# Dense work of the two SAGE layers moved inside their edge walks, one block of nodes a step

## The chip, the cores and the metric

The kernel runs on one core of a Trainium2 chip. The metric is the device time of one execution in microseconds, the median of the runs. One further execution was recorded by the hardware profiler; durations below come from that one.

## The reference, cut to what matters

A graph of 12,500 nodes with 128 features and 200,000 edges, sorted by destination, goes through four layers, each followed by a residual sum and a LayerNorm over features. The first layer is itself two SAGE convolutions:

```python
def _sage_conv(x, src, dst, W_l, b, W_r, num_nodes):
    aggr = _mean_aggregate(x, src, dst, num_nodes)   # mean over incoming edges of x[src]
    return aggr @ W_l + b + x @ W_r

x = jax.nn.relu(_sage_conv(node_fts, src, dst, W1_l, b1, W1_r, n))
x = jax.nn.relu(_sage_conv(x, src, dst, W2_l, b2, W2_r, n))
...
x = _layernorm(x + _L0_gnn_ref(...))       # the two SAGE convolutions
x = _layernorm(x + _L1_gnn_ref(...))       # GIN
x = _layernorm(x + _L2_gnn_ref(...))       # edge convolution with a maximum
x = _layernorm(x + _L3_gnn_ref(...))       # attention
```

The second SAGE convolution gathers rows of the first one's output at the source of every edge, and GIN gathers rows of the normed result. So a walk over the edges may not begin before the last row that it may gather has been written to DRAM.

## The kernel before, in words

Nodes lie in 98 blocks of 128 (one node per partition), edges in 196 chunks of 1024 (8 columns of 128). There are five passes over the edges, called walks: SAGE1, SAGE2, GIN, EDGE and GAT. In a walk GpSimd issues eight indirect DMAs for each chunk (`gather_chunk`, L443), which bring the source rows into a ring of four chunks. SyncE tells TensorE when a chunk is there (`announce`).

Because edges are sorted by destination, a walk of the kind summed here goes through 295 steps, each of which is a pair of one chunk and one block; from one step to the next either the chunk or the block advances by one. In a step VectorE makes a one-hot matrix of the chunk's destinations within the block (`one_hot`, L1000), TensorE multiplies it with the chunk's rows (`step`, eight products at L533, which show as 16 records), and VectorE adds the PSUM result to the block's row of `acc` (`add_step`, L1012). The next one-hot matrix is made before the last sum is added. The ring slot of a chunk may be filled again when its last step is done.

Block b can receive nothing more after step b + 195. The walk has 196 chunks, so from step 196 on (`CHUNKS`) one block after another is certain to be complete, whatever the data.

In the SAGE1 walk the first 189 steps are written out as straight code, because a sort of all edges for the last layer is cut into 171 stages, one of which follows each of the steps 18 to 188 on VectorE, with copies on ScalarE. All other steps stand in hardware loops.

Between walks there is dense work, in 49 groups of two blocks. For SAGE, `mean` (L1166, L1167) lays the block's own rows and its mean side by side in `work`, TensorE turns them (L536), ScalarE copies them back from PSUM (L742), TensorE adds the bias and multiplies with the two weight matrices (L533). For layer 1, ScalarE applies the Relu (L759) and stores the group to `h1_rows` (L753). GpSimd waits for all 49 stores before it gathers for SAGE2. Meanwhile SyncE loads all of `h1_rows` back into `Y` for the second layer's own rows (L298). For layer 2, VectorE adds the Relu to `X` (L1278) and takes statistics (L1094, L1098, L1100); after the last group one square root over all blocks (L737), one reciprocal, and then 14 lots of 7 blocks are normed in two passes (L1117, L1121) and stored to `x1_rows` by ScalarE (L821). GpSimd waits for the 14 stores before it gathers for GIN.

Names used later: `fed`, `turned`, `copied`, `mixed`, `used` and `stored` are semaphores that pass a group along this path; `key`, `first_node` and `inv` are tables in SBUF.

Of the kernel before, what the change touches and what calls it, by code (L numbers as in the profile page):

```python
# [61 lines left out]
WRITTEN_STEPS = 3 * -(-(FIRST_SORT_STEP + SORT_STAGES) // 3)  # L62
# [5 lines left out]
assert SORT_ROWS * SORT_COLS == EDGES and 1 << SORT_BITS == P * SORT_COLS and WRITTEN_STEPS < STEPS - 3  # L68
# [51 lines left out]
def gnn(nc, A, out):  # L120
# [4 lines left out]
    with ExitStack() as ctx:  # L125
# [107 lines left out]
        def as_chunks(v):  # L233
# [5 lines left out]
            dve_chain act_chain pool_turn degrees_ready starts_ready starts_out h1_loaded first_words first_idx_ready words_loaded words_ready sorted_samples  # L239
            col_out cols_out sqrt_in sqrt_out settled normed x1_out gin_ready rows_turned rows_copied scanned  # L240
# [55 lines left out]
        def _(sp):  # L296
# [50 lines left out]
            sp.wait_ge(stored["sage1"], 16 * GROUPS)  # L347
            load(Yn[:, :, :], h1_rows.rearrange("(b p) f -> p b f", p=P), "h1_loaded")
# [74 lines left out]
            store_lots(HALF, DVE_LOTS, "normed", LOTS)  # L423
# [12 lines left out]
        def _(pool):  # L436
# [94 lines left out]
        def _(pe):  # L531
# [12 lines left out]
            def walk(q, between=None):  # L544
# [19 lines left out]
                start = 0  # L564
                if between:
                    for k in range(1, WRITTEN_STEPS + 1):
                        step(k, k % 3)
                        between(k)
                    start = WRITTEN_STEPS // 3
                with pe.Fori(0, BLOCKS - start) as i:  # L570
                    for n in (1, 2, 3):
                        step(3 * i + (3 * start + n), n % 3)

            def dense(n, turn_of, mix_of):
# [5 lines left out]
                def last(g, half):  # L580
                    if n in ("sage2", "gin1"):
# [8 lines left out]
            def turn_sage(n):  # L590
                def f(g, half):
                    pe.wait_ge(fed[n], g + 1)
                    o = bank(TURN_BANK, half)
                    for i in range(2 * G):
                        last = turn(o[:, i * P:(i + 1) * P], fed_b[:, half, i, :])
                    last.then_inc(turned[n], 1)
                return f

            def mix_sage(n, layer):
                def f(g, half):  # L600
# [905 lines left out]
```

## Time and profile before

| | us |
|---|---|
| median of 3 runs | 11495.36 |
| lowest and highest run | 11489.2, 11572.54 |
| the profiled execution, device time | 11491.31 |
| the profiled execution, span of the core | 11489.6 |
| GpSimd busy in the span | 7838.6 |
| TensorE matmul busy | 5241.0 |
| VectorE busy | 4155.5 |
| ScalarE busy | 1852.7 |

The span is the part of the execution that the trace covers. GpSimd's busy time is nearly all in L443. The gathers of the five walks follow one another, and between two walks GpSimd stands still. These pauses are therefore where the rest of the kernel shows in the time.

### The profile page before, as it was taken

The numbers are of one execution on the slowest core, as the hardware profiler recorded it, in microseconds if no ns is written. First come the engines' busy times: TensorE is split into PE (matmuls) and PEld (weight loads), VectorE is DVE, ScalarE is ACT, GpSimd is POOL, SyncE is SP. The second block draws the span as 40 slices with busy tenths as digits, with TensorE's granted clock in tenths as the row PEclk, the third lists the DMA queues.
The fourth block names the chain that finished last, engine by engine and source line by source line (L and its number), as shares of the span: only waits on it lengthen the run. The fifth ranks groups of instructions, "written<-read, shape, count | busy, mean of one in ns | idle before, by whom it ended". The sixth has DMA issues, their size and how long they took to land. (4 is left out here: it accounts for less than half of the span.)

```text
span 11489.6 us, 121348 instructions
## 1 busy us (share of the span) xinstructions
PE 5241.0 (46%) x25191; PEld 4732.7 (41%) x25192; DVE 4155.5 (36%) x6326; ACT 1852.7 (16%) x4153; POOL 7838.6 (68%) x7979
## 2 busy tenths in 40 slices
PE   4444445844444464444444483333333225544442
PEld 4444444644444453444444252222222224444442
DVE  4555322122222243222222532222222266666666
ACT  0111000100000000000000212222222124444443
POOL 7777776277777736777777007777777747777776
PEclk7667666566666686666666655555555566666666
DMA  4222221222222212222222004444444342222222
GB/s 91 54 54 54 56 53 48 58 53 53 53 53 53 53 27 66 53 53 53 53 53 52 0 24 112 115 115 118 115 115 118 98 79 54 54 54 54 54 54 51
DMA packets 787649, 740.57 MB, mean 64 GB/s; under 512 B 354228, under 2 KB 631532, under 8 KB 787148
## 3 DMA queue, kind: packets, MB, share of 16 engines
q0 software_dynamic: 254016, 522.34, 18.7%
q1 hardware_dynamic: 467122, 174.14, 6.3%
q10 hardware_dynamic: 66432, 43.11, 1.2%
q8 instruction: 41, 0.67, 0.0%
q14 instruction: 38, 0.31, 0.0%
HBM read 601.97 MB, written 137.01 MB: 64 GB/s over the span
## 5 line engine op out<-in xcount | busy, mean ns | idle before, releaser
L533 PE MATMUL ps<-ring,onehot 128*128 x18880 | 3736.9, 382 | 4116.6 <-SPq L307 3039.1
L533 PEld LDWEIGHTS ps<-ring,onehot 128*128 128x128 f32 x18880 | 3529.9, 290 | 4323.3 <-issue 4323.3
L443 POOL DMA_INDIRECT ring<-z_rows,idx_ring x1568 | 1742.4, 1111 | 1056.4 <-DMA z_rows<-acc 578.8
L443 POOL DMA_INDIRECT ring<-h_rows,idx_ring x1568 | 1479.5, 944 | 724.0 <-issue 477.3
L443 POOL DMA_INDIRECT ring<-x_rows,idx_ring x1568 | 1479.4, 943 | 665.7 <-issue 477.6
L443 POOL DMA_INDIRECT ring<-wh_rows,idx_ring x1568 | 1480.7, 944 | 599.5 <-issue 472.7
L443 POOL DMA_INDIRECT ring<-in_x,idx_ring x1568 | 1484.1, 946 | 479.0 <-issue 476.4
L1000 DVE SCALAR_TENSOR_TENSOR onehot<-key,first_node,ps 128x1024 f32<-128x1024 f32 x1180 | 1509.0, 1279 | 796.6 <-issue 770.0
L1012 DVE TENSOR_TENSOR acc<-acc,ps 128x129 f32 x1180 | 337.9, 286 | 3448.1 <-PE ps L533 3447.5
L1369 DVE TENSOR_TENSOR_SCAN work<-onehot,work 128x1024 f32<-128x1024 bf16 x195 | 458.5, 2351 | 1752.7 <-ACT onehot L865 1752.7
L536 PE MATMUL ps<-ident,ring 128*128 128x128 f32 x1568 | 385.9, 428 | 1520.2 <-SPq L307 1520.2
L536 PEld LDWEIGHTS ps<-ident,ring 128*128 128x128 f32 x1568 | 307.5, 224 | 1590.9 <-SPq L307 1576.7
L742 ACT COPY work<-ps 128x256 f32<-128x256 f32 (+1 forms) x245 | 112.0, 457 | 4974.4 <-PE ps L536 4937.1
L909 ACT ACTIVATE onehot<-onehot,work 128x128 f32<-128x128 f32 x2360 | 721.4, 388 | 9.7
L536 PE MATMUL ps<-ident,work 128*128 128x128 f32 x2352 | 553.3, 394 | 295.9 <-DVE work L1111 167.1
L865 ACT COPY onehot<-ps 128x1024 f32<-128x1024 f32 x196 | 395.4, 2018 | 1667.5 <-PE ps L536 1667.5
L536 PEld LDWEIGHTS ps<-ident,work 128*128 128x128 f32 x2352 | 456.7, 213 | 341.5 <-DVE work L1111 168.7
L1056 DVE TENSOR_TENSOR work<-onehot,ps 128x1024 f32<-128x1024 f32 x295 | 360.3, 1221 | 70.1 <-DVE onehot L1000 70.1
L1061 DVE TENSOR_REDUCE work<-work 128x8 f32<-128x1024 f32 x295 | 357.6, 1212 | 0.1
L806 ACT COPY ps<-Y 128x1024 f32<-128x1024 f32 x157 | 162.5, 1035 | 803.5 <-DVE Y L1224 478.1
L906 ACT ACTIVATE work<-work 128x8 f32<-128x8 f32 x295 | 61.5, 208 | 1116.7 <-DVE work L1065 1116.7
L1063 DVE TENSOR_TENSOR work<-work,ring 128x8 f32<-128x8 f32 x295 | 51.0, 173 | 475.7 <-SPq L307 424.3
(158 smaller groups left out, 3107.9 us busy)
## 6 DMA issues: line engine op xcount, KB each, us to landing
max_rows<-ring SPq DMA_DIRECT2D x196, 512.0 KB, 4.8
onehot<-starts_dram SPq DMA_DIRECT2D x196, 256.0 KB, 3.7
ring<-in_x,idx_ring POOLq DMA_INDIRECT x1568
ring<-h_rows,idx_ring POOLq DMA_INDIRECT x1568
ring<-x_rows,idx_ring POOLq DMA_INDIRECT x1568
ring<-z_rows,idx_ring POOLq DMA_INDIRECT x1568
ring<-wh_rows,idx_ring POOLq DMA_INDIRECT x1568
idx_ring<-in_src SPq DMA_DIRECT2D x784, 4.0 KB, 1.6
```

The lines of the kernel that those rows point to most:

```text
L443: pool.indirect_dma_start(ring[:, r * J + j, 0:cols], None, table[q], bass.IndirectOffsetOnAxis(idx_ring[:, r, j:j + 1], 0)).then_inc(gath ...
L533: return nc.tensor.matmul(o, lhsT, rhs, start=start, stop=stop)
L536: return nc.tensor.transpose(o, a, ident[:, :])
L742: nc.scalar.copy(turned_b[:, half, 0:width, :].rearrange("p q n -> p (q n)"), ps[:, TURN_BANK + half, 0:width * P]).then_inc(copied[n], 1)
L806: nc.scalar.copy(halves(sort_ps, stage)[:, :, 1, :], halves(tile, stage)[:, :, 1, :]).then_inc(S["sort_in"], 1)
L865: nc.scalar.copy(rowsT[:, r % 2, :].rearrange("f (p j) -> f j p", j=J), ps[:, 2 * (r % 2):2 * (r % 2) + 2, :].rearrange("f a (j p) -> f (a ...
L909: last = nc.scalar.mul(at, at, score[:, n % 3, j:j + 1])
L1000: return c, v.scalar_tensor_tensor(out=onehot[:, buf, :, :], in0=wide(key[:, ds(c * J, J)], P), scalar=first_node[:, ds(block_of(k, c), 1) ...
L1012: v.tensor_tensor(to, to, ps[:, buf, 0:D + 1], ALU.add).then_inc(S["acc_done"], 1)
L1056: up(v.tensor_tensor(products, onehot[:, buf, :, :], ps[:, P_BANK + buf, 0:P].unsqueeze(1).to_broadcast([P, J, P]), ALU.mult))
L1061: link(v.tensor_reduce(score[:, buf, :], products, mybir.AxisListType.X, ALU.add))
L1369: v.tensor_tensor_scan(out=maxT[:, a, :], data0=starts_b[:, a, :], data1=rowsT[:, a, :], initial=-BIG if first else maxT[:, 1 - a, J * P - ...
```

## The change

The dense stages of both SAGE layers disappear as stages. From step 196 of the walk on, each step k carries one block b = k - 196: TensorE turns block b and mixes block b - 1 after the step's products (`sage_steps`). In the SAGE1 walk VectorE makes the block's reciprocal of the degree after each sum, ScalarE makes the mean, copies the turned block, applies the Relu of the block before it into `Yn` and stores it to `h1_rows` (64 KB a store). The second layer turns its own rows straight out of `Yn`, which is the part of `Y` that the load from DRAM used to fill, and this load is gone. In the SAGE2 walk ScalarE makes the mean and copies the turned block; VectorE adds block b - 2 to `X` and takes its statistics, ScalarE takes its root, VectorE norms block b - 3 in one instruction, and ScalarE stores it to `x1_rows`.

To carry this, steps 1 to 294 of the SAGE1 walk are written out now, and in the SAGE2 walk steps 196 to 294; the loop stands for the first 195. The small product of the last layer's weights and VectorE's other constants move from behind the SAGE1 walk to step 190 inside it. GpSimd waits for 98 stores in place of 49 and of 14.

```diff
+CONSTS_STEP = FIRST_SORT_STEP + SORT_STAGES + 1
+WRITTEN_FROM = {SAGE1: 1, SAGE2: 3 * ((CHUNKS - 1) // 3) + 1}
...
-            sp.wait_ge(stored["sage1"], 16 * GROUPS)
-            load(Yn[:, :, :], h1_rows.rearrange("(b p) f -> p b f", p=P), "h1_loaded")
             feed_gathers(SAGE2)
...
             gathers(SAGE1)
-            pool.wait_ge(stored["sage1"], 16 * GROUPS)
+            pool.wait_ge(stored["sage1"], 16 * BLOCKS)
             gathers(SAGE2)
-            pool.wait_ge(S["x1_out"], 16 * LOTS)
+            pool.wait_ge(stored["sage2"], 16 * BLOCKS)
...
+            def turn_sage(n, own, b):
+                pe.wait_ge(fed[n], b + 1)
+                o = bank(TURN_BANK, b % 2)
+                turn(o[:, 0:P], fed_b[:, b % 2, 0, :])
+                turn(o[:, P:2 * P], own[:, b, :]).then_inc(turned[n], 1)
+
+            def mix_sage(n, layer, b):
+                pe.wait_ge(copied[n], b + 1)
+                if n == "sage2" and b >= 2:
+                    pe.wait_ge(used[n], b - 1)
+                at = bank(MIX_BANK, b % 2)[:, 0:D]
+                mm(at, ones[0:1, :], sage_bias[0:1, layer, :], stop=False)
+                mm(at, turned_b[:, b % 2, 0, :], wts[f"l{layer + 1}"][:, :], start=False, stop=False)
+                mm(at, turned_b[:, b % 2, 1, :], wts[f"r{layer + 1}"][:, :], start=False).then_inc(mixed[n], 1)
...
+                    b = k - CHUNKS
+                    if 0 <= b < BLOCKS:
+                        turn_sage(n, own, b)
+                    if 1 <= b <= BLOCKS:
+                        mix_sage(n, layer, b - 1)
...
+            for b in range(BLOCKS + 3):
+                if b < BLOCKS:
+                    act.wait_ge(S["acc_done"], (STEPS + 1) + b + CHUNKS + 1)
+                    mean_block("sage2", b)
+                    copy_block("sage2", b)
+                if 2 <= b < BLOCKS + 2:
+                    sage2_root(b - 2)
+                if 3 <= b:
+                    sage2_store(b - 3)
...
+                b = k - CHUNKS
+                if 0 <= b < BLOCKS:
+                    dve.wait_ge(S["acc_done"], k + 1)
+                    link(v.tensor_scalar(inv[:, b:b + 1], acc[:, b, D:D + 1], 1.0, None, ALU.max))
+                    v.reciprocal(inv[:, b:b + 1], inv[:, b:b + 1]).then_inc(S["inv_ready"], 1)
...
+            def sage2_norm(b):
+                at = X[:, b, :]
+                dve.wait_ge(S["root_ready"], b + 1)
+                link(v.reciprocal(rstd[:, b:b + 1], rstd[:, b:b + 1]))
+                v.tensor_scalar(at, at, mv[:, b, 0:1], rstd[:, b:b + 1], ALU.subtract, ALU.mult).then_inc(S["normed"], 1)
+
+            def sage2_steps(k):
+                b = k - CHUNKS
+                if 3 <= b:
+                    sage2_norm(b - 3)
+                if 2 <= b:
+                    sage2_out(b - 2)
```

How the instructions stand on VectorE behind the SAGE2 walk before the change: the last sum of the walk, then the dense stage from its first group on.

```order
L1012 TENSOR_TENSOR acc<-acc,ps 128x129
L1166 COPY work<-Y 128x256
L1167 TENSOR_TENSOR work<-acc,inv 128x256
L1166 COPY work<-Y 128x256
L1167 TENSOR_TENSOR work<-acc,inv 128x256
L1166 COPY work<-Y 128x256
L1167 TENSOR_TENSOR work<-acc,inv 128x256
L1278 SCALAR_TENSOR_TENSOR X<-ps,X 128x256
L1094 BN_STATS lstat<-X 128x6 x2
L1098 BN_AGGR lmv<-lstat 128x2 x2
L1100 COPY mv<-lmv 128x4
```

And on VectorE in one step of the last third of the SAGE2 walk after it, from one one-hot matrix to the next:

```order
L1029 SCALAR_TENSOR_TENSOR onehot<-key,first_node,ps 128x1024
L1041 ISA
L1041 TENSOR_TENSOR acc<-acc,ps 128x129
L1315 RECIPROCAL rstd<-rstd 128x1
L1316 TENSOR_SCALAR X<-X,mv,rstd 128x128
L1305 SCALAR_TENSOR_TENSOR X<-ps,X 128x128
L1308 BN_STATS lstat<-X 128x6
L1309 BN_AGGR mv<-lstat 128x2
L1310 TENSOR_SCALAR rstd<-mv 128x1
L1021 TENSOR_LOAD chunk_at
L1021 ISA x2
L1029 ISA x2
```

Six instructions of three different blocks now stand between the sum of a step and the next one-hot matrix; the means and the copy of the own rows are gone from VectorE.

On TensorE in the same step after the change, from the last of the step's eight products to the first of the next step (`ident` is the identity of a turn, `Y` holds the second layer's own rows):

```order
L532 MATMUL ps<-ring,onehot 128x129
L535 MATMUL ps<-ident,work 128x128
L535 MATMUL ps<-ident,Y 128x128
L532 MATMUL ps<-sage_bias,ones 128x128
L532 MATMUL ps<-w_l,work 128x128
L532 MATMUL ps<-w_r,work 128x128
L548 TENSOR_LOAD chunk_at
L548 ISA x2
L549 REGISTER_ALU
L532 REGISTER_ALU
L532 ISA
```

Before the change nothing stood between the steps' products there; two turns and three products of a dense block are in between now.

## Rows read from the trace of the kernel before

**Rows 1.** Page, busy time of each engine over the span.

```profile
PE 5241.0 (46%) x25191; PEld 4732.7 (41%) x25192; DVE 4155.5 (36%) x6326; ACT 1852.7 (16%) x4153; POOL 7838.6 (68%) x7979
```

**Rows 2.** Waits: engine line waited for: us in total, times, longest us.

```profile
POOL ring L443 <- issue: 2381.5, 7814, 0.3
POOL ring L443 <- DMA h_rows<-acc: 246.4, 1, 246.4
POOL ring L443 <- DMA x_rows<-X: 188.1, 1, 188.1
```

**Rows 3.** Gathers of three walks: ns min/median/max, first and last start.

```profile
L443 POOL DMA_INDIRECT ring<-in_x,idx_ring x1568: 940/944/3754, 2.8 to 1963.5; - x196
L443 POOL DMA_INDIRECT ring<-h_rows,idx_ring x1568: 940/944/957, 2210.9 to 4167.0; - x196
L443 POOL DMA_INDIRECT ring<-x_rows,idx_ring x1568: 938/944/957, 4356.0 to 6312.0; - x196
```

**Rows 4.** Timeline, SAGE1 walk's end and stage behind it: start, us, engine.

```profile
1963.49 0.94 POOL L443 DMA_INDIRECT ring<-in_x,idx_ring  x1 [0.31 <-issue]
...
1967.22 5.22 PE L533 MATMUL ps<-ring,onehot 128*128 x32 [5.33 <-SPq L307]
...
1973.42 2.05 PE L533 MATMUL ps<-ring,onehot 128*128 x16 [0.97 <-DVE onehot L1000]
...
2208.36 0.39 ACT L759 ACTIVATE acc<-ps 128x256 f32<-128x256 f32 x1 [3.26 <-PE ps L533]
...
2210.85 0.95 POOL L443 DMA_INDIRECT ring<-h_rows,idx_ring  x1 [246.42 <-DMA h_rows<-acc]
```

**Rows 5.** Timeline, turns of one group at each seam and the next group's.

```profile
1997.37 1.06 PE L536 MATMUL ps<-ident,work 128*128 128x128 f32 x4
...
2001.97 1.06 PE L536 MATMUL ps<-ident,work 128*128 128x128 f32 x4
...
4186.55 0.66 PE L536 MATMUL ps<-ident,work 128*128 128x128 f32 x4
...
4189.16 0.65 PE L536 MATMUL ps<-ident,work 128*128 128x128 f32 x4
```

**Rows 6.** Timeline, steps of the SAGE2 walk, TensorE.

```profile
2242.91 2.05 PE L533 MATMUL ps<-ring,onehot 128*128 x16 [0.97 <-DVE onehot L1000]
...
3900.28 6.33 PE L533 MATMUL ps<-ring,onehot 128*128 x32 [6.20 <-SPq L307]
...
3910.19 3.81 PE L533 MATMUL ps<-ring,onehot 128*128 x16 [3.58 <-SPq L307]
...
4170.53 6.04 PE L533 MATMUL ps<-ring,onehot 128*128 x32 [4.40 <-SPq L307]
```

**Rows 7.** Windows: PE, PEld, DVE, ACT, POOL busy, clock, DMA share, GB/s.

```profile
1962.00:2210.00 248.00, 234.23 (x838) 184.45 (x838) 42.58 (x122) 47.51 (x98) 1.89 (x2) 0.53 0.10 28
4170.00:4360.00 190.00, 138.38 (x832) 107.38 (x832) 130.40 (x427) 30.19 (x51) 3.05 (x4) 0.89 0.11 35
1610.00:1910.00 300.00, 143.45 (x720) 136.84 (x721) 68.71 (x90) 0.00 (x0) 226.62 (x241) 0.65 0.21 53
```

**Rows 8.** Groups of 4170 to 4358 us: busy, mean ns.

```profile
L1094 DVE BATCH_NORM_STATS2 lstat<-X 128x6 f32 x92 | 22.4, 285 | 6.7
L1278 DVE SCALAR_TENSOR_TENSOR X<-ps,X 128x256 f32 x46 | 19.4, 422 | 15.6 <-PE ps L533 15.6
L1098 DVE BATCH_NORM_AGGREGATE lmv<-lstat 128x2 f32<-128x6 f32 x98 | 12.1, 165 | 7.1 <-DVE lstat L1094 0.2
```

**Rows 9.** Groups of the span: norming, copies, one-hot matrices, sums.

```profile
L1111 DVE TENSOR_SCALAR X<-X,mv,rstd x184 | 55.0, 342 | 0.0
L742 ACT COPY work<-ps 128x256 f32<-128x256 f32 (+1 forms) x245 | 112.0, 457 | 4974.4 <-PE ps L536 4937.1
L1000 DVE SCALAR_TENSOR_TENSOR onehot<-key,first_node,ps 128x1024 f32<-128x1024 f32 x1180 | 1509.0, 1279 | 796.6 <-issue 770.0
L1012 DVE TENSOR_TENSOR acc<-acc,ps 128x129 f32 x1180 | 337.9, 286 | 3448.1 <-PE ps L533 3447.5
```

**Rows 10.** Timeline, gathers beside two VectorE instructions.

```profile
8007.15 2.35 DVE L1369 TENSOR_TENSOR_SCAN work<-onehot,work 128x1024 f32<-128x1024 bf16 x1 [8.99 <-ACT onehot L865]
8007.96 2.30 POOL L443 DMA_INDIRECT ring<-z_rows,idx_ring  x1 [0.30 <-issue]
...
24.34 1.27 POOL L443 DMA_INDIRECT ring<-in_x,idx_ring  x1 [0.30 <-issue]
24.51 0.98 DVE L1203 CAST key<-Y 128x1568 int16<-128x1568 int32 x1 [4.11 <-DMA Y<-in_dst_before]
```

More of the change, by code:

```diff
@@ L563, in walk @@
                 step(0, 0)
[L564 to L572, printed above, removed]
+                written = WRITTEN_FROM[q] if between else STEPS
+                if written > 1:
+                    with pe.Fori(0, (written - 1) // 3) as i:
+                        for n in (1, 2, 3):
+                            step(3 * i + n, n % 3)
+                for k in range(written, STEPS):
+                    step(k, k % 3)
+                    between(k)
             def dense(n, turn_of, mix_of):
@@ L588, in bank, with sage_steps, f @@
                 return ps[:, which + half, :]
[L590 to L600, printed above, removed]
-                    pe.wait_ge(copied[n], g + 1)
-                    o = bank(MIX_BANK, half)
-                    for i in range(G):
-                        at = o[:, i * D:(i + 1) * D]
-                        mm(at, ones[0:1, :], sage_bias[0:1, layer, :], stop=False)
-                        mm(at, turned_b[:, half, i, :], wts[f"l{layer + 1}"][:, :], start=False, stop=False)
-                        last = mm(at, turned_b[:, half, G + i, :], wts[f"r{layer + 1}"][:, :], start=False)
-                    last.then_inc(mixed[n], 1)
+            def turn_sage(n, own, b):
[11 more added lines that the diff above has]
+                mm(at, turned_b[:, b % 2, 1, :], wts[f"r{layer + 1}"][:, :], start=False).then_inc(mixed[n], 1)
+            def sage_steps(n, layer, own):
+                def f(k):
+                    b = k - CHUNKS
[3 more added lines that the diff above has]
+                        mix_sage(n, layer, b - 1)
                 return f
@@ L666, in _ @@
             mm(ps[:, SIDE_BANK, 2 * P:2 * P + BLOCKS], ones[:, :], deg[:, :]).then_inc(S["counted_mm"], 1)
-            dense("sage1", turn_sage("sage1"), mix_sage("sage1", 0))
-            walk(SAGE2)
-            dense("sage2", turn_sage("sage2"), mix_sage("sage2", 1))
+            walk(SAGE2, sage_steps("sage2", 1, Yn))
             walk(GIN)
@@ L1163, in feed @@
                 return f
-            def mean(g, half, other):
-                v.tensor_copy(fed_b[:, half, G:2 * G, :], other[:, ds(g * G, G), :])
-                return v.tensor_tensor(fed_b[:, half, 0:G, :], acc[:, ds(g * G, G), 0:D],
-                                       wide(inv[:, ds(g * G, G)], D), ALU.mult)
             def x_group(g):
@@ L1272, in _, with sage2_out @@
             link(v.tensor_scalar(last_i[:, :], scan_b[:, :], 0.0, None, ALU.max))
[L1273 to L1288 removed]
+            dve.wait_ge(fed["sage1"], BLOCKS)
+            def sage2_out(b):
+                at = X[:, b, :]
+                dve.wait_ge(mixed["sage2"], b + 1)
+                v.scalar_tensor_tensor(out=at, in0=ps[:, MIX_BANK + b % 2, 0:D], scalar=0.0, in1=at,
+                                       op0=ALU.max, op1=ALU.add).then_inc(used["sage2"], 1)
+                dve.wait_ge(used["sage2"], b + 1)
+                link(v.bn_stats(lstat[:, b % LOT, :], at))
+                link(v.bn_aggr(mv[:, b, :], lstat[:, b % LOT, :]))
+                v.tensor_scalar(rstd[:, b:b + 1], mv[:, b, 1:2], LN_EPS, None, ALU.add).then_inc(S["var_ready"], 1)
+            def sage2_norm(b):
+                at = X[:, b, :]
+                dve.wait_ge(S["root_ready"], b + 1)
[7 more added lines that the diff above has]
+                    sage2_out(b - 2)
+            walk(SAGE2, sage2_steps)
+            for b in range(STEPS - CHUNKS, BLOCKS + 3):
+                sage2_steps(b + CHUNKS) if b < BLOCKS + 2 else sage2_norm(b - 3)
             walk(GIN)
```

117 lines of the change are left out of this document (59 added, 58 removed).

## The prediction

> **What bounds the kernel now.** I read the page's busy times first, then the waits of the busiest engine, then its work walk by walk, and last the timelines at the two seams that the change touches. GpSimd has the most work, 7838.6 of 11489.6 us [rows 1], all but little of it gathers. Inside a walk it never stops: in the SAGE2 walk 1568 gathers start from 2210.9 to 4167.0, one each 1.248 us (1956.1 / 1567), 0.94 of work and 0.30 between two [rows 3, 4]. So a chunk takes 9.98 us, and the kernel's time is that of its five walks plus GpSimd's pauses between them. Two pauses belong to this change: 246.4 us until the last store of `h1_rows`, and 188.1 us until the last store of `x1_rows` [rows 2]. They are the whole prize: 434.5 us, less what must still follow a walk's last gather.
>
> **Seam one.** The last gather ends at 1963.49 + 0.94 = 1964.43. TensorE starts on its chunk at 1967.22, 2.8 later, with three steps left (292, 293, 294), which end at 1973.42 + 2.05 = 1975.47: 8.2 us [rows 4]. Behind them nothing of the dense stage is left but what rides on these steps: turns of blocks 96 and 97, mixes of 95, 96 and 97. A group of two blocks, four turns and six products, takes 2001.97 - 1997.37 = 4.60 us at the lower clock and 4189.16 - 4186.55 = 2.61 at nearly the full one [rows 5]; so a block is 1.3 to 2.3 us. Two turns and three mixes are about 2.7 blocks, 3.5 to 6.2; I take 5.5, nearer the low clock, as the walk's own mean is 0.65 [rows 7]. From the last Relu's start to GpSimd's first gather it is 2210.85 - 2208.36 = 2.5, store included [rows 4]. New pause: 2.8 + 8.2 + 5.5 + 2.5 = 19.0. **Gain 246.4 - 19.0 = 227.4 us.** If all three steps ran at the low clock, 3.81 each against 2.05 [rows 6], the steps would take 11.4 and the dense part 6.2, a pause of 22.9; all fast, 6.2 and 3.5, it is 15.0. The gain is 223 to 231.
>
> **Seam two.** The last gather ends near 4167.9 [rows 3], TensorE starts at 4170.53 [rows 6], 2.6 later. The three steps and the dense part are as above, 8.2 + 5.5. Then the last block goes through VectorE and ScalarE alone: sum with Relu 0.42 at most, statistics 0.29 and 0.17 [rows 8], norming 0.34 [rows 9], and three one-column instructions whose price I bound by these, 0.1 to 0.3 each; with handovers 2 to 3, I take 2.6. The store I take at 2.1 (Relu's end, 2208.75, to 2210.85 [rows 4]). Sum 2.6 + 8.2 + 5.5 + 2.6 + 2.1 = 21.0. **Gain 188.1 - 21.0 = 167.1 us**, 162 to 172 by the same bounds.
>
> **What now lies inside the walk.** Work removed from between the walks isn't free if it makes a step longer than the gathers. The last 98 steps share the time of some 65 chunks, 295 steps on 1956 us, 6.63 us a step. TensorE: a step's products 3.81 us at the low clock [rows 6], plus a block's 2.3, makes 6.1; at the full clock 2.05 + 1.3 = 3.4. It fits at either clock, by 0.5 us at the lower. Two steps on one chunk are 12.2 against 9.98, but the next chunk has only one, and four ring slots let TensorE fall behind by three chunks before GpSimd sees it. VectorE: one-hot 1.28 and sum 0.29 [rows 9], and in SAGE2 0.42 + 0.29 + 0.17 + 0.34 and two columns of at most 0.3, 3.1 in all; its load of `chunk_at` and handovers add perhaps 1.5. ScalarE: a copy of 0.46 [rows 9], a mean and a Relu or root no longer than that. All hide under the gathers; the cover for them is GpSimd's 6.63 us a step, and if it failed TensorE's queue would be the first to show.
>
> Waits added: TensorE stands at `fed` of block b behind step k's products, but what it waits for (sum of step k - 1, reciprocal, mean, about 0.3 + 0.3 + 0.3 + 0.4) began when step k - 1's products ended and runs under those of step k. The mixes take what was turned a step earlier. VectorE waits for the mix of block b - 2, queued behind step k - 1; the one-hot matrix of k + 1 stands behind that wait, and TensorE needs it only after step k's products. In this order each handover has a step's time. The 98 stores of 64 KB are 6.4 MB in 650 us, 10 GB/s on top of 53 [rows 7]; they go through ScalarE's queue, not GpSimd's. The load of `Yn` began only when GpSimd was released and delayed nothing, so its removal is worth nothing. Clearing `acc` and the degree work hide as before under the next walk's first chunk. Written-out code: SAGE1, 189 steps of it, ran 1963.5 - 2.8 = 1960.7 us against 1956.1 for the looped walk [rows 3]; that bounds its price to 4.6 us a walk, and single long gathers of up to 3.75 account for most of it, so I take nothing.
>
> **The gather beside VectorE.** A gather beside the scan of the edge walk takes 2.30 us in place of 0.94, and ends 0.76 after the scan does; one beside a cast 1.27 [rows 10]. So some VectorE work on SBUF holds GpSimd up, and GpSimd has no slack in a walk. The change puts 98 norming instructions of 0.34 us into the SAGE2 walk, beside gathers. If a gather needs what VectorE holds at one moment of its 1.25 us, that moment falls into a norming with chance 0.34 / 1.25 and then waits half of it, 0.17: 98 x 0.17 x 0.34 / 1.25 = 4.5 us. The bound below is 0, if this form doesn't hold it; above, every one hits whole, 98 x 0.34 = 33, and with two one-column instructions a step in either walk, at 0.15 each, another 4 x 98 x 0.15 = 59: 92 us. I take 5, since in the rows even the scan, which is seven times as long, costs only 1.36. The Trainium skill (SBUF — State Buffer, Who interferes with whom) counts `tensor_scalar` from SBUF to SBUF among the operations that can take the ports shared with GpSimd for the whole instruction; by that rule each of them could cost up to its full length, the 92 us case.
>
> **Sum.** 227.4 + 167.1 - 5 = 389.5. From the span 11489.6: 11100.1; device time is 1.7 more than the span, 11101.8. The profiled run lies 4.1 under the median of the runs shown; with half of that added I forecast a median of **11104 us**. Own range of this case 11092 to 11130.
>
> **Rivals.**
> - *TensorE becomes the bound in the last third.* For: 6.1 of 6.63 us at the low clock, where one exposed handover of 0.5 us and another of 0.6 make 7.2. Then 98 x (7.2 - 6.63) = 56 us a walk, 112 in two: 11216. Against: the granted clock rises where TensorE is busy in longer stretches, 0.89 in stage two; but it was 0.53 in stage one, with TensorE busy for 234 of 248 us [rows 7], so I can't exclude it. Chance 0.07; its milder forms begin at 11120.
> - *VectorE holds the gathers up* by more than a few us: 46 to 92 us, 11145 to 11191. For: rows 10, and no slack. Against: short instructions. Chance 0.12.
> - *The chain runs one link a step, slower than before.* If the new waits close a circle, so that products, sum, reciprocal, mean, turn, copy and mix follow one another in each step, a SAGE1 step is 3.81 + 0.29 + 0.3 + 0.4 + 0.6 + 0.46 + 1.7 and six handovers of 0.1, 8.2 us; in SAGE2 the output, statistics and one-hot matrix come behind, 0.42 + 0.29 + 0.17 + 0.15 + 1.28 and 0.5, 11.0. Cost 98 x (8.2 - 6.63) + 98 x (11.0 - 6.63) = 582, less 394 gained: 188 slower, 11680. It decides from a mean step of 6.63 + 394 / 196 = 8.6 us on. The place is the wait of `mix_sage` on `used` and of `sage2_out` on `mixed`. Against: each is one or two blocks behind. Chance 0.04.
> - *The pause stays*, in part: some wait still holds the next walk until long after the last step, say half of both pauses, 11300; all of it, 11490. Against: the order of instructions has no other work behind the walk. Chance 0.04.
>
> The forecast has 0.73. The range goes to both milder rivals and leaves the far ones out: 11088 to 11175. About 1% (115 us) is what runs of this kernel tell from no change. Faster by over 1%, below 11380: 0.94; within 1%: 0.02; slower by over 1%: 0.04.
>
> **What the changed profile would show.** Right: GpSimd's wait for `h_rows` near 19 us and for `x_rows` near 21; first gather of SAGE2 near 1983, of GIN near 3966; gathers of median 944 ns with hardly more than 0.3 between them. Seam terms wrong: other waits, with the same 1956 us a walk. Held gathers: SAGE2's gathers over 1 us, beside the norming line. TensorE bound: waits of GpSimd for TensorE in the last 650 us of a walk, and a longer pause, since its arrears come due there. The circle: TensorE waiting for ScalarE or VectorE in each step. What would make the forecast wrong most easily is the 0.5 us between TensorE's step and the gathers' pace.

## The result and the profile after

The changed kernel takes **11087.35 us**, median of 4 runs (11085.26 to 11089.12), against 11492.41 of the kernel before on the same chip (4 runs): ratio 0.9631, 95% interval 0.959 to 0.9673. The forecast was 11104, with a range from 11088: the measured time lies 16.7 us under the forecast and 0.65 under the range. Runs of the kernel before fall into two groups 84 us apart, which the last experiments trace to one stage, and the ratio counts the one of its four runs that is of the upper group (the ratio of the medians is 0.9648).

The profiled execution took 11089.12 us, its span is 11086.8, so the span is 402.8 us shorter where I had summed 389.5. GpSimd's waits, the rows that answer to [rows 2] (engine, line, waited for: us in total, times, longest):

```profile
POOL ring L442 <- DMA z_rows<-acc: 576.4, 1, 576.4
...
POOL ring L442 <- DMA x_rows<-X: 17.9, 1, 17.9
...
POOL ring L442 <- DMA h_rows<-Y: 15.6, 1, 15.6
```

And its gathers, to be held against [rows 3] (count: ns min/median/max, first and last start):

```profile
L442 POOL DMA_INDIRECT ring<-in_x,idx_ring x1568: 940/944/3582, 2.7 to 1965.3; - x196
L442 POOL DMA_INDIRECT ring<-h_rows,idx_ring x1568: 938/944/997, 1981.8 to 3937.8; - x196
L442 POOL DMA_INDIRECT ring<-x_rows,idx_ring x1568: 940/944/961, 3956.7 to 5912.7; - x196
```

The pauses fell by 246.4 - 15.6 = 230.8 and 188.1 - 17.9 = 170.2 us. The SAGE2 walk is as long as before, 1956.0, and no gather in it took over 997 ns. SAGE1's last gather starts 1.8 later (1965.3 for 1963.5), and stretches that the change doesn't touch gave 2.4 (pause for `z_rows`, 578.8 before) and 1.9 (the EDGE walk).

Seam one in the timeline (start, us, engine, line, operation; idle before):

```profile
1965.25 0.94 POOL L442 DMA_INDIRECT ring<-in_x,idx_ring  x1 [0.30 <-issue]
...
1969.04 3.43 PE L532 MATMUL ps<-ring,onehot 128*128 x16 [2.89 <-SPq L308]
...
1972.32 0.27 PE L535 MATMUL ps<-ident,work 128*128 128x128 f32 x1
...
1972.63 0.48 PE L532 MATMUL ps<-sage_bias,ones 1*128 1x128 f32 x2
...
1973.04 0.49 PE L532 MATMUL ps<-w_l,work 128*128 128x128 f32 x2
...
1973.37 0.39 PE L532 MATMUL ps<-w_r,work 128*128 128x128 f32 x2
...
1973.59 1.95 PE L532 MATMUL ps<-ring,onehot 128*128 x16
...
1976.65 1.95 PE L532 MATMUL ps<-ring,onehot 128*128 x16
...
1979.69 0.28 ACT L772 ACTIVATE Y<-ps 128x128 f32<-128x128 f32 x1 [2.57 <-PE ps L532]
...
1981.79 0.94 POOL L442 DMA_INDIRECT ring<-h_rows,idx_ring  x1 [15.60 <-DMA h_rows<-Y]
```

Read downwards it is the forecast's chain with four measured terms: last gather's end (1966.19) to TensorE's start 2.85; steps 3.43 + 1.95 + 1.95 = 7.33; the rest up to the last Relu, that is dense work, 1979.69 - 1969.04 - 7.33 = 3.32; Relu's start to the first gather 2.10. Together 15.6. Only the first step, after 2.89 us of idle time, is slow; a dense block takes 1.3 us (1972.32 to 1973.59), the full-clock value, and the granted clock is 0.58 from 1969.0 to 1972.5 us and 1.00 from there to 1980.

Seam two ends in the part that VectorE and ScalarE do alone:

```profile
3941.42 3.69 PE L532 MATMUL ps<-ring,onehot 128*128 x16 [2.48 <-SPq L308]
...
3953.00 0.28 DVE L1305 SCALAR_TENSOR_TENSOR X<-ps,X 128x128 f32<-128x128 f32 x1
...
3954.49 0.35 DVE L1316 TENSOR_SCALAR X<-X,mv,rstd 128x128 f32<-128x128 f32 x1
3956.70 0.94 POOL L442 DMA_INDIRECT ring<-x_rows,idx_ring  x1 [17.95 <-DMA x_rows<-X]
```

Landing 2.7 (from 3938.74), steps 3.69 + 1.95 + 2.05 = 7.7, dense 3.9, sum to norm 1.84, store 1.86.

The last thirds of both walks in windows, as in [rows 7] (PE, PEld, DVE, ACT, POOL busy, clock, DMA share, GB/s):

```profile
1300.00:1960.00 660.00, 420.25 (x2336) 376.62 (x2336) 185.42 (x388) 98.89 (x282) 499.02 (x529) 0.73 0.25 63
3300.00:3930.00 630.00, 412.17 (x2250) 369.21 (x2250) 272.12 (x745) 78.33 (x281) 476.39 (x505) 0.72 0.25 63
```

TensorE works 64 to 65% of the time there, where the kernel before had 48% and a clock of 0.65 [rows 7].

### The profile page after: what moved, and what is told of

It is laid out like the page before. It is cut to its first block and busy times, and to the rows that moved or that the text cites. A ratio compares the mean times of both kernels' runs of the same rounds, so it can differ in the third digit from the quotient of the medians.

```text
span 11086.8 us, 120220 instructions
## 1 busy us (share of the span) xinstructions
PE 5120.4 (46%) x25191; PEld 4630.8 (42%) x25192; DVE 4170.0 (38%) x6588; ACT 1960.0 (18%) x4593; POOL 7839.2 (71%) x7979
## 5 line engine op out<-in xcount | busy, mean ns | idle before, releaser
L532 PE MATMUL ps<-ring,onehot 128*128 x18880 | 3699.8, 378 | 3858.8 <-SPq L308 2762.3
L532 PEld LDWEIGHTS ps<-ring,onehot 128*128 128x128 f32 x18880 | 3488.2, 286 | 4057.4 <-issue 4057.3
L442 POOL DMA_INDIRECT ring<-x_rows,idx_ring x1568 | 1479.4, 944 | 495.5 <-issue 477.6
L442 POOL DMA_INDIRECT ring<-h_rows,idx_ring x1568 | 1479.4, 943 | 493.2 <-issue 477.3
L535 PEld LDWEIGHTS ps<-ident,work 128*128 128x128 f32 x2156 | 427.7, 215 | 322.9 <-DVE work L1140 169.1
L745 ACT COPY work<-ps 128x256 f32<-128x256 f32 x147 | 54.7, 372 | 2110.9 <-PE ps L535 2071.9
L763 ACT ACTIVATE work<-acc,inv 128x128 f32<-128x128 f32 x196 | 78.7, 401 | 1443.8 <-DVE acc L1041 1347.1
```

Source lines behind the costliest of these rows:

```text
L442: pool.indirect_dma_start(ring[:, r * J + j, 0:cols], None, table[q], bass.IndirectOffsetOnAxis(idx_ring[:, r, j:j + 1], 0)).then_inc(gath ...
L532: return nc.tensor.matmul(o, lhsT, rhs, start=start, stop=stop)
L535: return nc.tensor.transpose(o, a, ident[:, :])
```

## Experiments

My theory: the gain is the two dense stages less a tail of a few blocks each, and within a walk the added work is free, because it is staggered over blocks and TensorE and VectorE have room. Against it stood held gathers, a TensorE near its limit, and the circle.

### Only the first layer in its walk

```diff
-WRITTEN_FROM = {SAGE1: 1, SAGE2: 3 * ((CHUNKS - 1) // 3) + 1}
+WRITTEN_FROM = {SAGE1: 1}
...
+            dense("sage2", turn_pairs("sage2"), mix_pairs("sage2", 1))
```

> Only layer 1's dense work rides in its walk; layer 2's stays a stage of 49 groups behind the SAGE2 walk, as before the change. Theory (the two seams are independent and the gain is GpSimd's pause, nothing else): the first pause stays 15.6 us as in the changed kernel, the second is again 188 us, and the time is 11087 + 170 = 11257 us. Rival (part of the gain came from elsewhere, such as the clock or the walks themselves, since the measured time is 17 us below the forecast): the time is off that by 10 us or more.

Measured 11252.4 (4 runs), ratio 0.9787, interval 0.9731 to 0.9842; expected was 11257. Its pauses are 15.3 and 188.2 us and its walks 1956: layer 1 brings its own share, layer 2 the other, and they add to within 5 us. One of the four runs took 11337.41, some 85 more than the others.

### The second layer's own rows loaded from DRAM again

```diff
+            sp.wait_ge(stored["sage1"], 16 * BLOCKS)
+            load(Yn[:, :, :], h1_rows.rearrange("(b p) f -> p b f", p=P), "h1_loaded")
             feed_gathers(SAGE2)
```

TensorE also waits for this load at its first block of layer 2.

> The changed kernel, but layer 1's rows are loaded from DRAM into SBUF again after the last store, as before the change, and TensorE waits for that load only at its first block of layer 2. Theory (rows that stay in SBUF are worth nothing by themselves, since the load began when GpSimd was let go and had a whole walk of time): 11087 us within 3 us. Rival (the 6.4 MB load delays the first gathers or the last walk's start): first gathers of SAGE2 land later, GpSimd waits for TensorE, 5 to 20 us more.

Measured 11082.57 (6 runs, 11079.95 to 11083.72); pauses 15.6 and 18.0, SAGE2 walk 1956.2. Keeping the rows in SBUF is worth nothing: the load had been hidden. The 4.8 us less than the changed kernel come from runs at another time; of the 6.7 between the two spans 3.1 lie in the EDGE walk (2214.1 for 2217.2), which the load doesn't touch.

### The stagger taken away

Block b is turned, mixed, summed, normed and stored in one step of the SAGE2 walk:

```diff
-                if 3 <= b:
-                    sage2_norm(b - 3)
-                if 2 <= b:
-                    sage2_out(b - 2)
+                if 0 <= b < BLOCKS:
+                    sage2_out(b)
+                    sage2_norm(b)
```

TensorE mixes block b in this same step too, ScalarE takes its root and stores it there, and GpSimd also waits for the walk's last step before it gathers for GIN.

> The stagger of the SAGE2 walk is taken out: in each step TensorE turns and mixes the same block, VectorE adds it, takes its statistics and norms it in that step, with ScalarE's copy and root in between. This is the circle that my slower rival described. From the changed kernel's rows: products 1.95 to 3.8, turn 0.5, copy 0.4, mix 1.2, sum and statistics 1.3, root 0.3, norming 0.6, value load and one-hot matrix 2.05: 8.3 to 10.2 us a step against 6.63. Theory (each of the stages must be a step apart, otherwise the walk is bound by the chain): SAGE2 walk longer by 98 x (1.7 to 3.5) = 165 to 345 us, time 11250 to 11430. Rival (the ring of four chunks and pauses between chunks hide it): less than 50 us more.

Measured 11432.32 in one run: 345 more than the changed kernel. Of these 309 are the SAGE2 walk and 45 the pause behind it (62.5 for 17.9), as TensorE still has steps left when the gathers end; the last step, for which GpSimd now waits, is at most 10 of them. Waits in its last third (3300 to 4240 us):

```profile
DVE X L1306 <- PE ps L533: 583.2, 92, 9.4
...
PE ps L533 <- DVE onehot L1030: 375.8, 91, 4.5
...
POOL ring L442 <- PE ps L533: 313.6, 44, 11.3
```

In each of 92 steps VectorE waits for TensorE's mix and TensorE for the next one-hot matrix, which stands behind that wait: the circle of the third rival. It makes a step 9.8 us (6.63 + 309 / 98; the walk grew by 309 to 2265.3). In the changed kernel TensorE waits in its last third for chunks alone (215.9 us from 3300 to 3930), and in a step VectorE's six dense instructions are of two blocks, b - 3 and b - 2. What makes the added work free is the order by blocks, not the mere fact that it lies inside the walk.

### Does VectorE hold the gathers?

Three kernels add VectorE work to each of the last steps of the SAGE2 walk, each on tiles that nobody reads: eight normings of 128x128 with two column scalars; four TENSOR_SCALAR of 128x384 with constants; four TENSOR_TENSOR of 128x384.

```diff
+                    for i in range(8):
+                        link(v.tensor_scalar(spare[:, 0, :], spare[:, 1, :], part_f[:, :], part_f[:, :],
+                                             ALU.subtract, ALU.mult))
```

> Eight more instructions of the norming's form (128x128, SBUF to SBUF, two one-column scalars), each on a spare tile and each waited for, in every step of the last third of the SAGE2 walk: 99 x 8 = 792. My forecast charged each norming 0.05 us of GpSimd's time (4.5 us for 98), up to 0.34 if it is always hit. Theory A (this form holds the gathers up): 792 x 0.05 = 40 us to 792 x 0.34 = 270 us on the SAGE2 walk, and gathers beside them of over 1 us. Theory B (it holds nothing, and the measured 1956.0 us of the walk is no accident of phase): the walk stays at 1956 to 1958 us; VectorE has 3.1 + 8 x 0.4 = 6.3 us a step against 6.63, so the pause at the end may grow by up to 4 us.

```diff
+                    for i in range(4):
+                        link(v.tensor_scalar(work4[:, 0, 1:4, :], work4[:, 1, 1:4, :], 2.0, -1.0, ALU.mult, ALU.add))
```

> As in the run with eight more normings, but four instructions of another form a step: 128x384, SBUF to SBUF, with two constants in place of two columns, 99 x 4 = 396 of about 0.35 us. The cast of 128x1568 in the trace of before, 0.98 us, lengthened the gather beside it by 0.33. Theory A (what holds a gather up is an instruction with one input and one output in SBUF that runs at two elements a cycle, and the norming with columns does not): these hold gathers, busy time of the SAGE2 gathers above 1479.4 us by 396 x 0.35^2 / (2 x 1.25) = 20 us or more. Theory B (only length counts, since a gather needs what VectorE holds at one short moment): likewise 20 us at most, and single gathers at most 0.35 us longer. Rival (short instructions never hold a gather up): below 1 us, as 792 normings cost 0.5.

```diff
+                    for i in range(4):
+                        link(v.tensor_tensor(work4[:, 0, 1:4, :], work4[:, 1, 1:4, :], work4[:, 1, 1:4, :], ALU.add))
```

> Four instructions a step with two inputs in SBUF, 128x384, 99 x 4 = 396 of about 0.45 us, linked one after the other. The scan of before, also with two inputs in SBUF and 2.35 us long, held gathers up by 1.36 us. If two inputs are what holds a gather: busy time of the SAGE2 gathers up by 396 x 0.45^2 / (2 x 1.25) = 32 us. If not: below 1 us, and the scan holds them for another reason.

One run each: 11125.46, 11106.27, 11109.68 us. The gathers of `h_rows` in the changed kernel and then in the three (busy us, mean ns; idle before, by releaser):

```profile
L442 POOL DMA_INDIRECT ring<-h_rows,idx_ring x1568 | 1479.4, 943 | 493.2 <-issue 477.3 <-DMA h_rows<-Y 15.6 <-PE ps L532 0.3
```

```profile
L443 POOL DMA_INDIRECT ring<-h_rows,idx_ring x1568 | 1479.9, 944 | 509.8 <-issue 474.9 <-PE ps L533 20.9 <-DMA h_rows<-Y 14.1
```

```profile
L442 POOL DMA_INDIRECT ring<-h_rows,idx_ring x1568 | 1490.6, 951 | 495.9 <-issue 477.4 <-DMA h_rows<-Y 18.5
```

```profile
L442 POOL DMA_INDIRECT ring<-h_rows,idx_ring x1568 | 1494.3, 953 | 492.5 <-issue 477.0 <-DMA h_rows<-Y 15.2 <-PE ps L532 0.3
```

About 790 more normings of 0.39 us cost the gathers 0.5 us in all, under 0.001 each: the form that the change adds doesn't hold them, and my 5 us should have been nothing. The wide forms do. Their two runs were on a chip where the gathers of `x_rows`, beside which nothing was added, took 1480.4 and 1480.3 us; over that the gathers of `h_rows` took 10.2 us more for 396 instructions of 396 ns, and 14.0 for as many of 564 ns, 0.03 and 0.04 each. That is about half of the 20 and 32 that I had expected from the chance of a hit. The longest gather grew from 997 ns to 1124 and 1317. So holding is real, and even there it is under a tenth of the instruction's length. Length doesn't decide it, as a norming and the wide instruction with constants take the same 0.39 us; whether the width does, or columns in place of constants, no run here separates.

The Trainium skill (SBUF — State Buffer, Who interferes with whom) counts `tensor_scalar` among the operations that can contend with GpSimd when their operands meet conditions, and says that an instruction with two SBUF inputs contends with GpSimd's reads of SBUF. Here the first kind held the gathers in one of the two forms tried (0.03 us each) and not in the other (under 0.001), and the second kind held them too (0.04).

The normings had another effect, which neither theory had: VectorE became the bound. It was busy 524 of 640 us, and one-hot matrices came late. Waits of that run, the first two from 3280 to 3950 us:

```profile
PE ps L533 <- DVE onehot L1030: 152.3, 85, 4.0
...
POOL ring L443 <- PE ps L533: 20.9, 15, 4.8
```

```profile
POOL ring L443 <- DMA x_rows<-X: 46.0, 1, 46.0
```

The pause for `x_rows` grew by 28 us to 46.0, where I had allowed 4.

### Sixteen more turns a step

```diff
+                for _ in range(16):
+                    turn(o[:, 2 * P:3 * P], ident[:, :])
                 turn(o[:, 0:P], fed_b[:, b % 2, 0, :])
```

> Sixteen more turns of 128x128 a block on TensorE in the last third of both SAGE walks, their results unused: at the full clock 16 x 0.14 = 2.2 us a step, at the low one 16 x 0.27 = 4.3. My forecast had a step at 6.1 us of 6.63 with the low clock and called that margin the point most likely to fail. Theory A (steps run at the low clock): 10.4 us a step, both walks longer by 98 x 3.8 = 370 us. Theory B (the dense work lets the clock rise within the step, as the trace of the changed kernel shows it: 3.4 for a first step, then 1.95): 3.4 or 1.95, plus 1.1, plus 2.2 to 3.3, at most 7.8 and 6.3 on average; the walks stay within 20 us of 1956 each and only the pauses grow, by 2 to 10 us each.

Measured 11093.91, one run. The same two windows:

```profile
1300.00:1960.00 660.00, 542.62 (x3839) 509.05 (x3839) 185.54 (x388) 98.89 (x282) 498.85 (x530) 0.86 0.25 63
3300.00:3930.00 630.00, 525.50 (x3757) 493.04 (x3757) 274.36 (x740) 75.24 (x279) 476.21 (x505) 0.87 0.25 63
```

TensorE got 16 turns more a step, and was busy 122 and 113 us more, but the granted clock rose from 0.73 to 0.86 and from 0.72 to 0.87, so the old work took less (322 ns in place of 364 for a record of a step's products, 3300 to 3930 us). GpSimd waited 2.4 us for it in each walk, the pauses grew to 18.2 and 19.6. The "0.5 us" that I saw between TensorE's step and the gathers' pace was far too little: I had priced the whole last third at the low clock.

### The same kernel once more, and the tail in another order

The last two steps of a walk add empty blocks. In the second kernel the last blocks' dense work goes ahead of them, and GpSimd waits for these steps only at the fourth ring slot of the next walk:

```diff
+                    if q in (SAGE1, SAGE2) and k == CHUNKS + BLOCKS - 1:
+                        between(k)
+                        between(k + 1)
                     step(k, k % 3)
...
+                    if q in (SAGE2, GIN) and r == RING - 1:
+                        pool.wait_ge(S["steps_done"], WALKS_BEFORE[q] * STEPS)
```

> The changed kernel itself once more, as the yardstick for the kernels beside it. In its trace the two pauses of GpSimd measured 15.6 and 17.9 us, and the forecast missed its median (11087.35) by 16.7 us, of which 6.5 lie in the two pauses and about 4 in stretches that the change does not touch (576.4 us pause, fourth walk). If those 4 are variation from run to run, this median lies within 6 us of 11087 on either side, and the pauses are again 15.6 and 17.9 within 0.5. If they belong to the change, the median is again 11085 to 11089.

> As changed, but the last blocks' dense work is done ahead of the two steps that close each walk (those only add empty blocks), and the first gathers of the next walk wait for the last steps at the fourth slot of the ring alone. Theory (the pause is a chain: landing 2.8, steps 7.3, dense 3.3, store 2.1): the steps after the first one leave the chain, 1.95 each, so each pause gets 3 to 4.5 us shorter (15.6 to about 12, 17.9 to about 14) and the time 6 to 9 us, against the changed kernel beside it. Rival (the dense part of the last block waits for VectorE or ScalarE rather than for TensorE): the pauses stay within 1 us and the time within 2.

The changed kernel took 11099.76 this time (6 runs, 11096.9 to 11102.14), 12.4 more than at first. It is neither of my cases: the gathers themselves were slower this time, 947 ns in the median for 944.

```profile
L442 POOL DMA_INDIRECT ring<-h_rows,idx_ring x1568: 942/947/1004, 1983.6 to 3943.7; - x196
```

This walk takes 1960.1 in place of 1956.0. The kernel before stood at 11500.98 beside it, and the ratio is 0.9637 (0.9608 to 0.9667), as before. So the same kernel at two times is nearly as far apart as the forecast's error. Whether that is the chip or the time isn't shown: the first four experiments bear the same chip number on record as these, and had 944 ns. The pause for `h_rows` is 13.8 here. TensorE had no idle time ahead of the last chunk, and its first step on it ran at the full clock:

```profile
1972.23 2.05 PE L532 MATMUL ps<-ring,onehot 128*128 x16
```


The other tail took 11092.79 (6 runs), 7.0 less. The pause for `x_rows` fell from 18.0 to 14.6, as expected; the one for `h_rows` from 13.8 to 13.4 only. There TensorE stood 1.17 us for ScalarE's mean ahead of the last turn, and the mixes behind it ran at the low clock (0.72 and 0.79 us for the bias in place of 0.48; granted 0.54). Half of the theory held, and at that seam the rival did. The two pauses give 3.8 us; that the time fell by the 6 to 9 forecast is in part luck, as the rest lies outside them.

### The same treatment for the first GIN layer

One block a step in the last third of the GIN walk, with a tile of its own for the statistics:

```diff
+            def gin_steps(k):
+                b = k - CHUNKS
+                if 0 <= b < BLOCKS:
+                    dve.wait_ge(S["acc_done"], 2 * (STEPS + 1) + k + 1)
+                    if b >= 2:
+                        dve.wait_ge(turned["gin1"], b - 1)
+                    v.scalar_tensor_tensor(out=fed_b[:, b % 2, 0, :], in0=X[:, b, :], scalar=eps1[:, :],
+                                           in1=acc[:, b, 0:D], op0=ALU.mult, op1=ALU.add).then_inc(fed["gin1"], 1)
+                if 2 <= b < BLOCKS + 2:
+                    gin_use(b - 2)
```

> As changed, and the third walk gets the same treatment: the first dense layer of the GIN part runs one block a step inside its last third (VectorE: input sum 128x128, bias, statistics per pair of blocks in a tile of their own; TensorE: one turn and one 128x128 product; ScalarE: one copy). Theory (GpSimd hides what the other engines do in a walk, as in the first two): the stage of 49 turns that the trace shows from 5925.7 to 6004 goes, about 78 us, and 2 us of tail stay, so the pause of 576.4 becomes about 500, the walk stays 1956 within 2, the time is 74 to 78 us less: about 11010. Rival one (VectorE's TENSOR_SCALAR or statistics hold gathers or it falls behind): the walk grows by 5 us or more. Rival two (the clock falls in the stages behind): the rest of the pause, 497 us, grows.

> Both of the former. Theory: the gains add up, 80 to 87 us below the changed kernel beside it, about 11003. Rival: one takes away what the other gains, and the sum is over 4 us short of the two single gains.

Measured **11014.91** (6 runs), ratio to the kernel before 0.9565 (0.9536 to 0.9595), and 84.9 less than the changed kernel beside it (0.9924). GpSimd's waits in that kernel:

```profile
POOL ring L442 <- DMA z_rows<-acc: 495.0, 1, 495.0
...
POOL ring L442 <- DMA x_rows<-X: 17.7, 1, 17.7
POOL ring L442 <- DMA h_rows<-Y: 13.9, 1, 13.9
```

The pause lost 81.3 us, and the GIN walk took 1960.1 (1959.8 beside it). That is 3 to 7 more than I had summed; I can't say from what. The other 3.6 us lie behind it: the EDGE walk took 2215.9 for 2217.0, the GAT walk 1984.6 for 1985.7 and the pause between them 94.4 for 96.0. Both together took 11010.97 (6 runs), ratio 0.9561: 3.9 less than this one alone, 3.0 short of the sum of the two gains. It has the lowest median of the study, though its runs (11009.33 to 11016.86) overlap with those of the other (11012.62 to 11020.02).

### The two groups of the kernel before

The kernel before gave 11484 to 11486 in five runs beside the first experiments and 11567 to 11570 in six. A first profiled run fell in the lower group and told nothing:

> The kernel before, once more. Beside the first call it ran in two groups, 11484 to 11486 us and 11567 to 11570, while the changed kernel stayed within 4 us in all its runs. Its trace had the dense stage of layer 1 at a granted clock of 0.53 and 4.60 us a group, that of layer 2 at 0.89 and 2.7. Theory: the two groups differ in one dense stage, which runs as a whole at the low or at the high clock: 49 x (4.6 - 2.9) = 83 us. If this run falls into the upper group, the stage behind the SAGE2 walk has 0.5 to 0.6 of the clock and takes 270 us instead of 188; if it falls into the lower group, its trace looks as before and tells nothing. Rival: the walks or the last layers carry the difference.

It measured 11488.01. As the changed kernel never showed the upper group, and the one with layer 1 alone did once, I sought it in the dense stage of layer 2, and put 96 products ahead of each dense stage of the kernel before:

```diff
+                    if isinstance(g, int) and g == 0:
+                        for _ in range(96):
+                            mm(o[:, 0:P], ident[:, :], ident[:, :])
                     for i in range(2 * G):
```

> The kernel before, with 96 products of 128x128 back to back on TensorE ahead of the first turn of each of its two dense SAGE stages (their result is overwritten). Theory (the clock at which a dense stage runs is carried in from what TensorE did ahead of it; stage one stood at 0.53 and took 4.60 us a group, stage two at 0.89 and took 2.61): behind the burst stage one runs at over 0.85, 49 groups at 2.6, and takes 97 us less, while two bursts cost 25 to 40 us each: the pause of 246.4 becomes 175 to 190, that of 188.1 becomes 213 to 228, the time is 20 to 50 us less than before, and no run lies 84 us above the others. Rival (the stage's own mix of turns and small products holds the clock down): stage one stays near 0.53, both pauses only grow by the burst, the time is 50 to 80 us more.

> The kernel before, once more with a profile, in the hope of a run of its upper group (near 11570 to 11585). Theory: in such a run the whole difference of 84 us lies in the dense stage behind SAGE2, at a granted clock near 0.5 in place of 0.89: 49 groups at 4.3 in place of 2.6, pause 188 to about 272. Rival: it lies in the walks or in another stage. A run of the lower group tells nothing new.

> The same once more: a run of the upper group has its 84 us in the pause for x_rows (theory) or elsewhere (rival); a run of the lower group tells nothing new.

> The same once more: a run of the upper group has its 84 us in the pause for x_rows (theory) or elsewhere (rival); a run of the lower group tells nothing new.

The three further runs measured 11571.74, 11571.69 and 11572.81, all of the upper group, with pauses for `x_rows` of 272.4, 273.1 and 273.0 us; the theory said 272. The window over the stage in the first of them:

```profile
4170.00:4440.00 270.00, 232.22 (x832) 182.46 (x832) 128.53 (x427) 30.18 (x51) 0.14 (x1) 0.51 0.08 24
```

The same 832 records take TensorE 232 us at a clock of 0.51 and 138 at 0.89 [rows 7]. Its first products there and, below, those of the kernel before as first profiled:

```profile
4179.26 1.19 PE L536 MATMUL ps<-ident,work 128*128 128x128 f32 x8 [1.33 <-DVE work L1167]
4180.59 0.62 PE L533 MATMUL ps<-sage_bias,ones 1*128 1x128 f32 x2
4181.14 0.80 PE L533 MATMUL ps<-w_l,work 128*128 128x128 f32 x2
```

```profile
4180.47 1.19 PE L536 MATMUL ps<-ident,work 128*128 128x128 f32 x8 [1.33 <-DVE work L1167]
4181.80 0.48 PE L533 MATMUL ps<-sage_bias,ones 1*128 1x128 f32 x2
4182.21 0.49 PE L533 MATMUL ps<-w_l,work 128*128 128x128 f32 x2
```

The turns are alike in both, 1.19 us for eight, at the full clock. Then the clock falls in the one and not in the other, and stays so for the whole stage. In the other two runs of the upper group it also falls after the same full-clock turns, within 2.2 us of their start. A stretch inside each stage, first stage two (lower and upper group), then stage one (before and with the burst), each with the columns of [rows 7]:

```profile
4200.00:4300.00 100.00, 92.68 (x561) 70.96 (x560) 66.29 (x278) 20.48 (x35) 0.00 (x0) 1.00 0.00 0
```

```profile
4200.00:4300.00 100.00, 100.00 (x350) 78.18 (x349) 42.06 (x172) 12.29 (x21) 0.00 (x0) 0.50 0.00 0
```

```profile
2000.00:2200.00 200.00, 200.00 (x698) 156.48 (x698) 27.92 (x90) 41.69 (x86) 0.00 (x0) 0.50 0.09 28
```

```profile
2000.00:2130.00 130.00, 129.76 (x837) 104.17 (x836) 30.95 (x100) 46.74 (x96) 0.00 (x0) 1.00 0.16 48
```

With the burst, the window over stage one of the kernel before reads:

```profile
1962.00:2134.00 172.00, 159.39 (x1036) 132.43 (x1035) 42.56 (x122) 47.51 (x98) 1.90 (x3) 0.95 0.14 41
```

The burst itself:

```profile
1982.82 24.50 PE L533 MATMUL ps<-ident 128*128 128x128 f32 x192 [0.53 <-DVE work L1170]
```

It is entered at the low clock (0.50 from 1980 to 1984 us) and left at the full one, and the stage that stood at 0.53 [rows 7] then keeps the full clock to its end. Pauses 170.4 and 209.5, 11431.93 us (10 runs, 11429.05 to 11433.66), 56.1 less than before by the medians, where 20 to 50 were expected (ratio 0.9936, 0.9913 to 0.9958). Both pauses lie 4 us under the theory's ranges, as a burst took 24.5 us, less than I had put. None of these runs was of an upper group, where 4 of 15 of the kernel before beside it were; ten runs make that likely and not certain.

So the rival is out: the stage's own mix of turns and small products doesn't by itself hold the clock down, as stage one ran at 1.00 with it. For stage one the theory holds, as only what TensorE did ahead of it was changed. For stage two, the clock at entry isn't the whole of it: all three runs of the upper group entered at the full clock and lost it among their first products. What decides it there, when the traces look alike up to it, stays open.

## Why the forecast was right, and where it was not

The forecast failed in two terms of its sum and in the low end of its range. The dense part behind each walk, priced at 5.5 us near the low clock, took 3.3 and 3.9 us at the full one, and the 5 us for held gathers were not there. The low end was itself the sum with every term at its best, and the measured time lies 0.65 us below it.

- **What bounds the kernel, right.** Walks of 1956 us and pauses; the change moved the pauses alone.
- **Seam one, mis-sized by 3.4** (19.0 forecast, 15.6 measured). Landing 2.8 was 2.85. Steps 8.2 were 7.3. **The dense part, 5.5, was 3.3**: the largest miss. I chose a value near the low clock because the walk's mean is 0.65. But in the last chunk TensorE works nearly without a break (10.6 of 11 us), and over 1969 to 1980 us the granted clock is 0.87, 1.00 from 1972.5 on, where all of the dense part lies. The mean of a walk is one of idle and busy stretches and doesn't give the clock of the stretch that counts. The store, 2.5, was 2.1: the old one followed a Relu over two blocks.
- **Seam two, mis-sized by 3.0** (21.0 forecast, 18.0 measured): steps 8.2 for 7.7, dense part 5.5 for 3.9, VectorE's tail 2.6 for 1.8, store 2.1 for 1.9, landing 2.6 for 2.7.
- **Held gathers, wrong**: 5 us forecast, none measured (busy time of the SAGE2 gathers 1479.4 us, 1479.5 before), and 790 more normings confirm it. I carried the price of a scan of 128x1024 and a cast of 128x1568 over to another form.
- **TensorE's and VectorE's room**: TensorE fits, as forecast, but by much more than 0.5 us a step. I took 0.53 at 234 of 248 us busy [rows 7] as a sign that this work holds the clock down; the burst shows that the same work keeps the full clock.
- **Load, constants, clearing, written-out code at nothing**: right for the load by experiment; SAGE1's last gather came 1.8 later, within the 4.6 that I had allowed.
- **The circle**: not in this change, but real: 9.8 us a step for the 11.0 that I had priced.
- **The sum and the range.** Of the 13.3 us between the two spans, 6.4 are the seams, 5 the held gathers, and the rest is what untouched stretches gave and took. From there to the 16.7 us between forecast and median it is 2.2 that I had added for the median, and 1.8 by which the profiled run lay above its median this time, less 0.6 by which the device time exceeded the span by more (2.3 for 1.7). The step that failed in the range is its low end: with both seams at their best bounds (246.4 - 15.0 = 231.4, and 172) and no held gather, the span is 11086.2 and the device time 11087.9. So 11088 was the best case by its own terms, and left nothing for other stretches, or for gathers that differ by 3 ns in 944 from one time to another, 12 us in all.
- **Luck.** That the time fell just outside the range and not inside is chance: the same kernel took 11099.76 at another time, which is inside. The two terms stay wrong all the same, as the pauses were 13.8 and 18.0 then and the SAGE2 walk was within 0.3 us of the GIN walk (1960.1 and 1959.8).

## What to carry to other kernels

Work between two passes of a bound engine is worth moving inside the pass for nearly its whole length, if each engine takes another block than its neighbours, so that each handover has a step's time; with the second layer's work done in one step for one block, this kernel was 345 us slower. Price the tail that stays by the clock of the very stretch in which it runs, and let a range's ends go past the best and worst sum by what untouched stretches and runs at another time vary.

## What the runs showed of the hardware

- The same dense stage on TensorE stays, as a whole, at one of the two levels of the clock: at 0.50 (1.2 GHz) with TensorE busy for 200 of 200 us, or at 1.00 (2.4 GHz) with it busy for 93 of 100. A burst of 24.5 us ahead of stage one moved it from the lower to the upper level. Stage two began at the upper one in all profiled runs of the kernel before and lost it within 2.2 us in three of five. That is worth 84 us for this stage and made the kernel before jump between two times, which the changed one has not done in any run.
- More turns a step made the clock rise (0.73 to 0.86) and so paid for part of themselves.
- Whether VectorE holds an indirect gather depends on the form and not on the length alone: under 0.001 us per 128x128 norming with column scalars (0.39 us long), 0.03 per 128x384 instruction with constants (0.40 us), 0.04 per 128x384 instruction with two inputs (0.56 us).
